# The third block's experts: a pair and a lone expert interleaved step by step, and combines added to x by the vector engine

## The edit

The passes are grouped: a pair with a lone expert, a pair with a lone expert, and the last pair by itself. In the first two groups each step takes one unit of each expert of the pair and one unit (three hidden tiles) of the lone expert, and the order in which the units are loaded follows. The two passes of a group have PSUM banks and y2 copies of their own. A result is combined in two halves through a pair of banks (the last half through another pair), and the vector engine adds each half to x, instead of four banks that gather all passes. The slot weights (p2) are made after the first copy of hidden values instead of before, and the biases by rank are made in four pieces between the copies of the dispatch. The lines before that were replaced are left out below except at the top.

```diff
 BIG, SMALL_CAP = 3 * P // 4, P // 4
-PASSES = ((2, 7), (0,), (3, 6), (1,), (4, 5))
+PASSES = ((2, 7), (1,), (3, 6), (0,), (4, 5))
+TOGETHER = ((0, 1), (2, 3), (4,))
 SLOTS2 = len(PASSES) * P
 UPE2 = FT2 // 3
-ORDER2 = [(r, U) for ranks in PASSES for U in range(UPE2) for r in ranks]
+ORDER2 = [(r, U) for g in TOGETHER for U in range(UPE2) for i in g for r in PASSES[i]]
 BLOCK = [ranks[0] * P for ranks in PASSES]
 LONE = [len(ranks) == 1 for ranks in PASSES]
 
 
 def unit2_at(i, U, which=0):
 
-    return U_E2 + UPE2 * sum(len(ranks) for ranks in PASSES[:i]) + U * len(PASSES[i]) + which
+    return U_E2 + ORDER2.index((PASSES[i][which], U))
 
...
 
 
-def ups_before(i):
-    return FT2 * lone_before(i) + UPE2 * twin_before(i)
+def twin_ups(i, U):
+
+    return (FT2 + UPE2) * lone_before(i) + U * (4 if i + 1 < len(PASSES) else 1)
+
+
+def lone_ups(i, F):
+    return (FT2 + UPE2) * lone_before(i) + 4 * (F // 3) + 1 + F % 3
+
+
+UPS2 = FT2 * sum(LONE) + UPE2 * (len(PASSES) - sum(LONE))
 
...
         o += 8 * P
-        pe_in2 = view(scratch, o, NH, P)
-        pwe2 = view(scratch, o + NH * P, N)
-        y2 = view(scratch, o + NH * P + N, D)
-        assert o + NH * P + N + D <= 8192
+        pe_in2 = [view(scratch, o + p * NH * P, NH, P) for p in range(2)]
+        o += 2 * NH * P
+        pwe2 = [view(scratch, o + p * N, N) for p in range(2)]
+        y2 = [view(scratch, o + 2 * N + p * D, D) for p in range(2)]
+        assert o + 2 * N + 2 * D <= 8192
...
-                    if i:
-                        g.wait_ge(sem("turn2"), i)
-                    g.tensor_copy(pe_in2, p2[:, :, BLOCK[i]:BLOCK[i] + P]).then_inc(sem("stage2"), 1)
+                    if i > 1:
+                        g.wait_ge(sem("turn2"), i - 1)
+                    g.tensor_copy(pe_in2[i % 2], p2[:, :, BLOCK[i]:BLOCK[i] + P]).then_inc(sem("stage2"), 1)
...
+            def turned_weights(i):
+                pe.wait_ge(sem("stage2"), i + 1)
+                if i > 1:
+                    pe.wait_ge(sem("out_taken"), 2 * (i - i % 2))
+                for h in range(NH):
+                    last = nc.tensor.transpose(ps[:, 6 + i % 2, h * P:(h + 1) * P], pe_in2[i % 2][:, h, :],
+                                               ident[:, :])
+                last.then_inc(sem("turn2"), 1)
+
+            def combine_half(i, c):
+                final = i == len(PASSES) - 1
+                bank = 2 if final and c else 6
+                if c == 0:
+                    pe.wait_ge(sem("pwe2_ready"), i + 1 + (i % 2 == 0 and not final))
+                pe.wait_ge(sem("y2_ready"), i * 2 + c + 1)
+                if i + c and bank == 6:
+                    pe.wait_ge(sem("out_taken"), 2 * i + c)
+                for h in range(NH):
+                    if i == 0:
+                        mm(ps[:, bank + h, 0:HD], wT8[:, h * P:(h + 1) * P], b2r[:, c * HD:(c + 1) * HD],
+                           start=True, stop=False, skip_group_check=True)
+                    last = mm(ps[:, bank + h, 0:HD], pwe2[i % 2][:, h * P:(h + 1) * P],
+                              y2[i % 2][:, c * HD:(c + 1) * HD], start=i > 0, stop=True, skip_group_check=True)
+                last.then_inc(sem("combined2"), 1)
+
+            def lone_up(i, F):
+                u, ft = unit2_at(i, F // 3), F % 3
+                if ft == 0:
+                    arrived(u)
+                for k in range(KD):
+                    b = (ft * 12 + k) * P
+                    last = mm(ps[:, 1, 0:P], unit(u)[:, b:b + P], xsel2[:, k, BLOCK[i]:BLOCK[i] + P],
+                              start=k == 0, stop=k == KD - 1)
+                last.then_inc(sem("up2"), 1)
+
+            def lone_down(i, F):
+                u, ft = unit2_at(i, F // 3), F % 3
+                if F == 0 and i > 1:
+                    pe.wait_ge(sem("y2_ready"), 2 * (i - 2) + 2)
+                pe.wait_ge(sem("mid2"), lone_before(i) * FT2 + F + 1)
+                for c in range(2):
+                    b = (ft * 12 + KD) * P + c * HD
+                    last = mm(ps[:, 2 + c, 0:HD], mid2[F % 2], unit(u)[:, b:b + HD],
+                              start=F == 0, stop=F == FT2 - 1)
+                    if F == FT2 - 1 and c == 0:
+                        last.then_inc(sem("y2_first"), 1)
+                if ft == 2:
+                    used(u, last)
+
+            def owner(i, U, j):
+                return unit2_at(i, U, j == 3)
+
+            def twin_up(i, U, bank):
+                arrived(owner(i, U, 0))
+                arrived(owner(i, U, 3))
+                for k in range(KD):
+                    for j in range(4):
+                        c = BLOCK[i] + 32 * j
+                        w = unit(owner(i, U, j)).rearrange("p (f b n) -> p f b n", f=3, b=12)
+                        last = mm(ps[32 * j:32 * j + 32, bank, 0:3 * P], xsel2[:, k, c:c + 32], w[:, :, k, :],
                                   start=k == 0, stop=k == KD - 1)
+                last.then_inc(sem("up2"), 1)
+
+            def twin_turn(i, U, bank):
+                pe.wait_ge(sem("h2_ready"), twin_before(i) * UPE2 + U + 1)
+                for f in range(3):
+                    last = nc.tensor.transpose(ps[:, bank, f * P:(f + 1) * P], h2[:, f * P:(f + 1) * P],
+                                               ident[:, :])
+                last.then_inc(sem("h2_turn"), 1)
+
+            def twin_down(i, U, c):
+                for f in range(3):
+                    if c == 0:
+                        pe.wait_ge(sem("h2T_ready"), 3 * (T + U) + f + 1)
+                    b = (f * 12 + KD) * P + c * HD
+                    for j in range(4):
+                        last = mm(ps[32 * j:32 * j + 32, 4 + c, 0:HD], h2T[:, f, 32 * j:32 * j + 32],
+                                  unit(owner(i, U, j))[:, b:b + HD], start=U == 0 and f == 0,
+                                  stop=U == UPE2 - 1 and f == 2)
+                        if c and f == 2 and j >= 2:
+                            used(owner(i, U, j), last)
+                if U == UPE2 - 1 and c == 0:
+                    last.then_inc(sem("y2_first"), 1)
+
+            def together(i):
                 for U in range(UPE2):
+                    twin_up(i, U, 0)
+                    lone_up(i + 1, 3 * U)
+                    if i and U < 2:
+                        combine_half(i - 2 + U, 0)
+                    twin_turn(i, U, 0)
+                    if i and U < 2:
+                        combine_half(i - 2 + U, 1)
+                    lone_down(i + 1, 3 * U)
+                    lone_up(i + 1, 3 * U + 1)
+                    twin_down(i, U, 0)
+                    lone_down(i + 1, 3 * U + 1)
+                    lone_up(i + 1, 3 * U + 2)
+                    twin_down(i, U, 1)
+                    lone_down(i + 1, 3 * U + 2)
+                    if U == 2:
+                        turned_weights(i)
+                        turned_weights(i + 1)
+
+            def alone(i):
+                for U in range(UPE2):
+                    twin_up(i, U, U % 2)
+                    if U < 2:
+                        combine_half(i - 2 + U, 0)
+                    if U:
+                        twin_down(i, U - 1, 1)
+                    if U < 2:
+                        combine_half(i - 2 + U, 1)
+                    if U == 2:
+                        turned_weights(i)
+                    twin_turn(i, U, U % 2)
+                    twin_down(i, U, 0)
+                twin_down(i, UPE2 - 1, 1)
 
             def experts2():
                 pe.wait_ge(sem("w2T_ready"), 1)
                 pe.wait_ge(sem("onehots_ready"), 2)
                 dispatch2(p2, 0)
+                for group in TOGETHER:
+                    if len(group) == 2:
+                        together(group[0])
                     else:
+                        alone(group[0])
+                for c in range(2):
+                    combine_half(len(PASSES) - 1, c)
...
+                act.wait_ge(sem("fb1_ready"), E2 // 2)
+
+                def lone(i, F):
+                    at = PASSES[i][0] * FT2 + F
+                    act.wait_ge(sem("up2"), lone_ups(i, F) + 1)
+                    A(mid2[F % 2], ps[:, 1, 0:P], ACT.Relu, bias=fb1p[:, at:at + 1]).then_inc(sem("mid2"), 1)
+
+                def twin(i, U, bank):
+                    act.wait_ge(sem("h2_turn"), twin_before(i) * UPE2 + U + 1)
+                    for f in range(3):
+                        for r, own in ((PASSES[i][0], slice(0, BIG)), (PASSES[i][1], slice(BIG, P))):
+                            at = r * FT2 + 3 * U + f
+                            last = A(h2T[:, f, own], ps[:, bank, f * P + own.start:f * P + own.stop],
+                                     ACT.Relu, bias=fb1p[:, at:at + 1])
+                        last.then_inc(sem("h2T_ready"), 1)
+
+                def weight(i):
+                    act.wait_ge(sem("turn2"), i + 1)
+                    A(pwe2[i % 2], ps[:, 6 + i % 2, 0:N], ACT.Copy).then_inc(sem("pwe2_ready"), 1)
+
```

(113 more changed lines are left out.)

9 lines of the change are left out of this document (2 added, 7 removed).

## The program it belongs to

```python
x = x + _L2_ffn_ref(_layernorm(x, axis=-1)[None], ...)[0]

def _L2_ffn_ref(x, W1, b1, W2, b2, Wr1, br1, Wr2, br2):
    E = 8
    K = 2
    D = 768
    F = 4 * D
    h = jax.nn.relu(jnp.einsum('bsd,hd->bsh', x, Wr1) + br1)
    score = jnp.einsum('bsd,ed->bse', h, Wr2) + br2
    _, idx = jax.lax.top_k(score, K)
    mask = (jax.nn.one_hot(idx, E) > 0).any(axis=-2)
    w = jax.nn.softmax(jnp.where(mask, score, -jnp.inf), axis=-1)
    out = jnp.zeros_like(x)
    for e in range(E):
        mid = jax.nn.relu(jnp.einsum('bsd,fd->bsf', x, W1[e]) + b1[e])
        ye = jnp.einsum('bsf,df->bsd', mid, W2[e]) + b2[e]
        out = out + w[..., e:e + 1] * ye
    return out
```

## Baseline

| what | before |
|---|---|
| median of 3 runs | 2560.45 us |
| profiled execution, its own time | 2549.09 us |
| its span | 2547.5 us |
| mean granted TensorE clock | 0.881 of full speed |
| PE busy | 1987.3 us (78%) |
| DVE busy | 528.1 us (21%) |
| ACT busy | 522.5 us (21%) |
| moved by DMA | 686.67 MB, mean 270 GB/s |
| chain that ended last | PE 49%, DMA 33%, ACT 10%, DVE 5% |

### Profiler output for the unedited kernel

One profiled execution on the slowest core, in us unless ns is written; L12 is line 12 of the kernel. 1 busy time (PEld: TensorE's weight loads), 2 busy tenths in 40 slices (PEclk: granted clock), 3 DMA queues, 4 the chain that ended last, 5 costly groups with the idle time before them and its releaser, 6 DMA issues.

```text
span 2547.5 us, 33343 instructions
## 1 busy us (share of the span) xinstructions
PE 1987.3 (78%) x14568; PEld 1080.6 (42%) x14568; DVE 528.1 (21%) x891; ACT 522.5 (21%) x978; POOL 261.0 (10%) x373
## 2 busy tenths in 40 slices
PE   9999999999768566557767766665667779899777
PEld 5753377335565222223333422222247437365343
DVE  6037710674353000000000000000033300000121
ACT  0159710894230000000000000000022111111100
POOL 1227700572000000000000000000000000000000
PEclk9999999999779877888888977877776799999979
DMA  5520022000504999999999999999930599897932
GB/s 193 136 112 1 1 112 112 1 1 1 223 1 170 428 428 430 429 430 429 427 429 428 428 429 427 411 429 424 429 159 0 246 428 373 348 420 302 380 141 88
DMA packets 80344, 686.67 MB, mean 270 GB/s; under 512 B 42953, under 2 KB 42953, under 8 KB 43346
## 3 DMA queue, kind: packets, MB, share of 16 engines
q1 hardware_dynamic: 80210, 684.67, 64.9%
HBM read 683.86 MB, written 0.79 MB: 269 GB/s over the span
## 4 chain that ended last, share of the span: by engine, by line
PE 49%; DMA 33%; ACT 10%; DVE 5%; issue 2%; SPq 1%; POOL 0%; DVEq 0%; ACTq 0%; POOLq 0%
DMA ring<-in_weights 17%; DMA late<-in_weights 16%; PE ps L637 8%; ACT ps L1497 5%; PE ps L1011 4%; PE ps L1022 3%; PE ps L1214 3%; PE ps L1190 3%; PE ps L950 3%; PE ps L776 2%; PE ps L1174 2%; PE ps L1231 2%; ACT late L1472 2%; PE ps L790 1%; PE ps L756 1%
## 5 line engine op out<-in xcount | busy, mean ns | idle before, releaser
L1011 PE MATMUL ps<-ring,scratch 128*32 128x256 f32 x3120 | 243.4, 460 | 160.9 <-DMA ring<-in_weights 160.9
L1824 DVE TENSOR_TENSOR scratch<-ps,qTs 128x1024 f32<-128x1024 f32 x192 | 231.2, 1222 | 204.2 <-ACT ps L1497 202.2
L1011 PEld LDWEIGHTS ps<-ring,scratch 128*32 128x32 f32 x3120 | 107.7, 129 | 293.3 <-DMA ring<-in_weights 203.1
L1955 DVE TENSOR_TENSOR scratch<-scratch,ps 128x128 f32<-128x128 f32 x96 | 27.7, 288 | 918.0 <-ACT scratch L1593 918.0
L1497 ACT ACTIVATE ps<-ps,bgr 128x1024 f32<-128x1024 f32 x192 | 204.8, 1084 | 30.4 <-PE ps L776 28.8
L776 PE MATMUL ps<-late 64*128 64x512 f32 x768 | 199.5, 624 | 10.8 <-DVE scratch L1824 9.7
L1011 PE MATMUL ps<-late,scratch 128*32 128x256 f32 x1488 | 121.7, 477 | 81.8 <-DMA late<-in_weights 72.5
L1593 ACT ACTIVATE scratch<-ps 128x128 f32<-128x128 f32 x96 | 26.6, 277 | 765.7 <-PE ps L1011 765.7
L1022 PE MATMUL ps<-ring,scratch 128*32 128x384 f32 x1040 | 136.7, 626 | 23.8 <-ACT scratch L1595 23.8
L552 POOL TENSOR_TENSOR scratch<-scratch 128x512 f32<-128x512 f32 x96 | 121.7, 1268 | 301.0 <-DVE scratch L1824 294.7
L532 POOL TENSOR_TENSOR late<-late,mask 32x256 f32<-32x256 f32 x192 | 113.4, 606 | 61.2 <-ACT late L1444 53.1
(11 more groups left out here) (337 smaller groups left out, 2456.8 us busy)
## 6 DMA issues: line engine op xcount, KB each, us to landing
ring<-in_weights SPq DMA_DIRECT2D x197, 2304.0 KB, 21.6
late<-in_weights SPq DMA_DIRECT2D x91, 2304.0 KB, 21.1
qTs<-in_qT SPq DMA_DIRECT2D x32, 96.0 KB, 3.0
x<-in_x SPq DMA_DIRECT2D x1, 768.0 KB, 4.5
out<-x SPq DMA_DIRECT2D x1, 768.0 KB, 3.6
sm<-in_small SPq DMA_DIRECT2D x1, 347.0 KB, 5.0
bgr<-in_small SPq DMA_DIRECT2D x16, 0.8 KB
scratch<-in_edges SPq DMA_DIRECT2D x1, 51.0 KB, 1.9
```

What stands on the lines that cost most here:

```text
L1011: last = mm(ps[32 * j:32 * j + 32, 0, 0:2 * P], xe[par][:, 3 * part + kk, :], unit(u)[:, b:b + 2 * P], start=part == 0 and kk == 0, stop=p ...
L1824: tt(prod(c)[:, bs, :, :], ps[:, b:b + 2, :].rearrange("p a (i n) -> p a i n", n=NB), q_re[:, c % 4, c // 4, :].rearrange("p (b i) -> p b ...
```

## Timing with the edit

New time over old: 0.9922, so faster.

The changed kernel takes 2542.9 us (median of 5 runs, 2534.87 to 2543.7) against 2560.45 us (median of 5 runs, 2551.92 to 2561.39); the ratio is 0.9922 with an interval of 0.9905 to 0.994. It is faster by 17.5 us, where 42 us were forecast, and lies outside the range of 2504 to 2533 us.

A forecast was written before the change was run, and what follows sets the result against it. It took the expert stage, 403 us, to be bound by the tensor engine at 355 us (transfers 343 us). Of the 48 us between, 6 us were charged off, leaving 42: 2560.45 - 42 = 2518 us, range 2504 to 2533.

The forecast's parts named there:

- Faster, through the idle time of the pairs: Third block's expert stage: mixing transfer-paced pairs with tensor-paced lone passes gains 42 us; faster by over 0.5% given 0.94.
- The change removes little work: the multiplies stay: Expert stage: multiplies stay, five final adds replace one; tensor engine's six windows of before sum to 355 us.
- One floor for the whole stage: Expert stage, now 403 us: floors of 355 us for the tensor engine and 343 us for transfers at 432 GB/s.
- Six microseconds for the last pair, the bursts of loads and the halves of a combine: Expert stage: 6 us charged, an estimate, for the lone last pair, loads freed in threes and combine halves waiting.
- The early start: Stage's start: biases hide behind the dispatch, slot weights behind the first step; some 6 to 9 us of 10 go.
- The named way to slower, loads in bursts of three that land late: Mixed steps: loads 3.5 us late in 16 steps cost 56 us, giving about 2574 us; slower given 0.02.
- the forecast's rival: Mixed steps: bursts of three loads land late as two steps fill the ring, about 2574 us; slower given 0.02.

## Afterwards

### Why the forecast had the side right and the size wrong

The main cause of the measured outcome: the interleave took the waits for transfers out of the mixed groups, but the tensor engine, which paces these groups now, has more to do in them than it had one after the other; and the last pair, which has no lone expert to go with, still goes at the pace of the transfers. With half the bytes transferred, the changed kernel's two mixed groups stayed at 140.03 and 151.4 us to within 0.04 us, and only the last pair fell, from 95.3 to 83.5 us. With half the bytes in both kernels, the changed one needs 374.9 us for the stage and the one before 369.3 us.

- **Faster, through the idle time of the pairs: right.** The forecast read from the windows that the transfers paced the pairs and the tensor engine the lone passes, and that mixing them removes the idle time. From the end of the dispatch to the last add the stage went from 405.8 to 386.7 us. Transfers cost the kernel before 36.5 us (405.8 against 369.3 us with half the bytes) and the changed one 11.8 us.
- **"The change removes little work: the multiplies stay": wrong, the main miss.** The sum took the tensor engine's 355 us of before for its time after. The matmuls are indeed the same, but their order and the place of the bias cost time: with half the bytes transferred the engine was busy for 346 us in the stage of the kernel before and for 363 us in that of the changed one. With transfers out of the way, a pair's step and a lone expert's three tiles took 9.03 and 7.89 us one after the other, 16.9 us in all, and the mixed step that does both took 17.35 us. In a mixed step the engine goes three times from the pair's 32-wide tiles back to the full array. A lone down behind such tiles took 1.49 us, where one behind other lone matmuls takes 1.29 us. Put into one stretch, the lone expert's work let the step fall from 17.35 to 16.3 us. Done in 12 of 16 steps this shortened the stage by 10.3 us, of which some 7.3 us are the new order and 3 us a higher granted clock in steps that the edit left alone. The page TensorEngine Tiling (Array Packing) of the Trainium skill says under Key Properties that a change of the tiling mode drains the tensor engine. The trace agrees: the load of full weights starts only when the tiles' matmuls are nearly through, 0.62 us after the load before it. Part of the 1.05 us is another thing, the first lone down waiting for its relu.
- **The layer's bias, not priced at all.** Its eight matmuls used to run while the tensor engine waited for the one-hots. The change put them into the first combine, in a group that the tensor engine paces. Made before the dispatch again, they gave back 5.5 us in that step (26.18 to 20.65 us) and 6.6 us in the stage. 3.9 us of the 5.5 are their work, and 1.6 us a fall of the granted clock in that step (0.53 from 2174 to 2176 us).
- **One floor for the whole stage: wrong.** The forecast took the larger of two totals, 355 us for the tensor engine and 343 us for the transfers, as if one could lend to the other anywhere. A ring of six slots holds two mixed steps, so a slow mixed step is paid at once, and the last pair can't have been loaded ahead. The two limits stand one behind the other: 140 + 151 us at the tensor engine's pace and then 95 us at the transfers', where 83.5 us would do without them.
- **Six microseconds for the last pair, the bursts of loads and the halves of a combine: too small.** The transfers of the last pair alone cost 11.8 us (with two ups behind their waits at a granted clock of 0.71 and 0.74, 5.67 and 5.42 us instead of 3.87 to 4.08), and even with half the bytes it was 3.6 us longer than before, in the two steps that now carry combines. Outside that list stand 7.3 us for the order of the mixed steps (in 12 of 16) and 5.5 us for the bias.
- **The early start, "some 6 to 9 us" of a wait of 10 us: right in size, the wait misread.** The 10 us were the vector engine's work. The tensor engine spent the first four on its ups, stood idle for 6.3 us, and then ran its first downs at a granted clock of 0.55, in 3.71 us instead of 2.14 us. Undoing the early start in the changed kernel brought back 7.5 us, 7.1 of them in the first group: 4.9 us of wait and 2.2 us of matmuls at the lower clock. Alone in the kernel before, the early start shortened the first step by 7.9 us and the stage by 6.0 us, as the first pair, paced by transfers, didn't keep all of it. So of the 19.1 us by which the stage fell, the interleave and the new combines brought 11.6 us.
- **The named way to slower, loads in bursts of three that land late: did not happen.** Halving every load changed neither mixed group, and the changed kernel's mixed groups hold no wait for a transfer. Such waits were first seen, 1.5 us in the first group and 2.8 us in the second, when the mixed step had been brought to 16.3 us, about the 16.4 us that three loads take (an estimate: 2304 KB is 2.36 MB, at the 432 GB/s seen at full flow). So the forecast's rival was near: it is the next limit, 1 us below the step as it is.

What stays open is how the 1.05 us of a step divide between the returns to the full array and the relu, as the one run changed both, and why the clock fell in some kernels and not in others behind waits of similar length.

### What to carry to other kernels

When two kinds of steps with opposite limits are interleaved, price the mixed step itself: same matmuls are not same time if tile shapes alternate, so keep each shape in one stretch. Don't take the larger of two totals for a stage whose buffer holds only two steps; add up the parts, each at its own limit. And work that ran free in one engine's wait is no longer free when the change moves it into a stretch that this engine paces; halving all transfers in both kernels shows within two runs which stretches those are. Look at the granted clock of a step, too, before its time is put down to an edit.

### What was not expected of the hardware

Eight profiled executions that run the same code up to the third block ended the dispatch at two kinds of times: 2010.2 to 2010.4 us in three, 2018.0 to 2022.7 us in five. The difference shows long before the stage. Between 715 and 800 us, in the first block's end and the second's start, the granted clock was 0.84 in the execution of before and 0.73 in that of the changed kernel, with 55 and 28 GB/s transferred (windows of before, then of after, same columns as above):

```profile
715.00:800.00 85.00, 69.17 (x324) 54.85 (x324) 47.94 (x170) 18.51 (x36) 1.85 (x4) 0.84 0.15 55
```

```profile
715.00:800.00 85.00, 71.81 (x319) 60.80 (x319) 49.99 (x170) 17.43 (x34) 1.85 (x4) 0.73 0.07 28
```

The other late executions had 0.70 to 0.73 there, the other early ones 0.83 and 0.84. What decides between them wasn't tried. It is a matter of some 8 to 12 us, as large as most effects here, so single times of this kernel say little about an edit of 5 us. The stage's length says more: the first group took 140.03 us in three kernels that share it.

In the last pair of the changed kernel two ups that followed waits for transfers took 5.42 and 5.67 us, at a granted clock of 0.74 and 0.71, where others took 3.87 to 4.08 us. So a wait can be paid again in the matmuls behind it. It need not be: with the lone expert's work in one stretch and with the bias in idle time, the last pair waited longer for transfers (9.4 and 9.7 us, against 7.7 us) and ran at 1.00 throughout, 1.4 and 1.1 us shorter in all. A difference of one or two microseconds between two kernels here can be the clock's alone.
